# A gated convolution block on eight cores: one projection in three split passes, and a convolution's first tap moved to PSUM

## The chip, the cores and the metric

The kernel runs on all 8 cores of one Trainium2 chip, as one launch. The time is the device time of the slowest core in microseconds (us). A core has a matrix engine (TensorE, PE in the profile; PEld is its weight loads), a vector engine (VectorE, DVE), an activation engine (ScalarE, ACT), a third elementwise engine (GpSimd, POOL), and a sync engine (SyncE, SP) that issues all the DMA transfers here.

## The reference

The input x is (4, 128, 128, 512) in float32: batch, channels C, rows F, time T. One block is computed:

```
y   = x * rsqrt(mean_c(x^2) + 1e-6) * g_norm          # over the 128 channels
ab  = w_in (512x128) @ y + b_in;  a, b = halves of 256 channels
y   = a * sigmoid(b)                                   # 256 channels
y   = depthwise 3x3 conv(y, w_dw) + b_dw               # rows padded 1/1, time padded 2/0
y   = silu(y)
out = x + w_out (128x256) @ y + b_out
```

## The kernel before

**Split of the work.** Each core takes one batch element and one half of the rows: 64 output rows (`HALF`) of 512 time steps for 128 channels, with one row of overlap. The lower half is handed over with its rows reversed, so that every core runs the same program. Work goes by pairs of rows: 32 pairs (`PAIRS`) and 33 fronts (`FRONTS`, a front is the two rows that a step reads in). A front has four units, for each of its rows `r` and each of the two halves of 128 hidden channels: `h = 0` (called z0 or block half here) and `h = 1` (z1 or tap half).

**The stages of a front m.** SP loads two rows of x (`load`). ACT squares them (`square`), PE adds the squares over the channels (`sum_squares`), DVE writes the mean (`mean_squares`), SP gathers the 1024 means over the partitions (`gather_ms`), POOL raises them to the power of minus one half (`inverse_rms`), SP writes them to DRAM (`send_rinv`) and reads them back broadcast over the partitions (`spread_rinv`). POOL multiplies (`normalise`), ACT rounds the product to the float32r format (`xn_high`), and POOL subtracts to get the remainder (`xn_low`). PE multiplies with the input weights in three passes, low weights by high data, high by high, high by low (`three_pass`, called by `project_in`), first for b and then for a. ACT makes the sigmoid of b from a Tanh and an Identity (`sigmoid`), and DVE forms a times that (`gate`).

**Two ways to convolve.** The half h = 0 is convolved on PE: SP moves the channels to another layout (`move_y`), ACT and POOL split them (`block_high`, `block_low`), PE runs 12 matmuls in each of four groups (`conv`), ACT applies Silu (`silu_block`) and SP moves the result back (`move_z`). The half h = 1 is convolved by nine taps on whole rows: ACT does the first one, a scaled copy (`first_tap`, line 434), into the SBUF tile `z1`, and DVE adds the other eight in order (`tap(m, 0)` to `tap(m, 7)`, line 579). The first of these eight reads `z1`, the middle ones read and write the PSUM tile `p_tap`, and the last, `tap(m, 7)`, writes `z1`. ACT then applies Silu (`silu_taps`, line 445) into `s1`.

**The output projection.** `project_out(m, r)` (lines 706 and 708) multiplies `s1` by the second half of `wout` and `z0` by the first half, both in float32, into one PSUM bank; a float32 product shows as two MATMUL records. DVE adds the bias and x (`add_residual`, line 592) and SP stores.

**What sets the order.** Every engine runs one queue that is written out by hand; semaphores join them. In step s of the steady part the queues run as follows.

- ACT: silu_taps(s-3), sigmoid(s,0), silu_block(s-2,0), xn_high(s+1), sigmoid(s,1), silu_block(s-2,1), sigmoid(s,2), silu_block(s-2,2), square(s+3), sigmoid(s,3), block_high(s), silu_block(s-2,3), first_tap(s-1).
- DVE: add_residual(s-4,1), mean_squares(s+2), tap(s-2,0), gate(s,0), taps 1 and 2, gate(s,1), tap 3, gate(s,2), taps 4 and 5, add_residual(s-3,0), tap 6, gate(s,3), tap(s-2,7).
- POOL: normalise(s+1), inverse_rms(s+2), xn_low(s+1), block_low(s).
- PE: project_in(s,0), conv(s-2,0), project_in(s,1), conv(s-2,1), project_in(s,2), conv(s-2,2), project_out(s-3,0), project_in(s,3), conv(s-2,3), project_out(s-3,1), sum_squares(s+3).
- SP: gather_ms(s+2), store(s-4), load(s+4), move_y(s,0), send_rinv(s+2), move_y(s,1), spread_rinv(s+2), move_z(s-2).

Ahead of the steps stand hand-written queues for the first fronts. There ACT has `square(4)` in front of `sigmoid(1, 0)`, and `blocks_high(1)` in front of `block_high(0)`; SP issues `load(4)` last of all.

## Time and profile before

| | us |
|---|---|
| median of 3 runs | 564.87 (564.2 to 564.92) |
| the profiled execution | 563.79 |
| its span, slowest core (core 5) | 562.0 |
| spans of the other cores | 557.0 to 560.1 |
| PE busy | 514.3 (92%) |
| DVE busy | 510.9 (91%) |
| ACT busy | 405.4 (72%) |
| POOL busy | 282.3 (50%) |
| DMA engines, share of the span | 59.4% |

The span runs from the first to the last instruction. Busy times are sums over the span; matmuls are pipelined and their ends modelled, so for PE the distance between starts tells more than the busy time. In the timelines a row is the start, the duration, the engine, the line, the operation with output and inputs, and in brackets the idle time before it with what ended it. Two instructions in a row on ACT or DVE overlap by some tenths of a microsecond, so the next start comes before the end of a row.

### The profile page before, as it was taken

The numbers are of one execution on the slowest core, as the hardware profiler recorded it, in microseconds if no ns is written. First come the engines' busy times: TensorE is split into PE (matmuls) and PEld (weight loads), VectorE is DVE, ScalarE is ACT, GpSimd is POOL, SyncE is SP. The second block draws the span as 40 slices with busy tenths as digits, with TensorE's granted clock in tenths as the row PEclk, the third lists the DMA queues.
The fourth block names the chain that finished last, engine by engine and source line by source line (L and its number), as shares of the span: only waits on it lengthen the run. The fifth ranks groups of instructions, "written<-read, shape, count | busy, mean of one in ns | idle before, by whom it ended". The sixth has DMA issues, their size and how long they took to land.

```text
span 562.0 us, 8624 instructions; the slowest of 8 cores (557.0 to 562.0 us)
## 1 busy us (share of the span) xinstructions
PE 514.3 (92%) x2836; PEld 387.9 (69%) x2836; DVE 510.9 (91%) x552; ACT 405.4 (72%) x563; POOL 282.3 (50%) x140
## 2 busy tenths in 40 slices
PE   2435899999999999999999999999999999999995
PEld 0222777777777877777777778777777777877771
DVE  2642799999999999999999999999999999999993
ACT  3324688877878777887777787787887777877750
POOL 3504466555555566665455555666555555554110
PEclk9977799999999999999999999999999999999997
DMA  7362457666666667666566667676666666554423
GB/s 161 95 150 37 99 129 170 173 154 182 151 168 171 187 178 160 180 171 180 153 172 158 164 179 186 154 187 174 176 172 161 149 177 168 145 136 127 113 75 112
DMA packets 62576, 86.20 MB, mean 153 GB/s; under 512 B 15940, under 2 KB 49348, under 8 KB 62532
## 3 DMA queue, kind: packets, MB, share of 16 engines
q1 hardware_dynamic: 62532, 85.65, 59.4%
q8 instruction: 23, 0.38, 0.3%
q14 instruction: 21, 0.17, 0.1%
HBM read 34.50 MB, written 16.91 MB: 91 GB/s over the span
## 4 chain that ended last, share of the span: by engine, by line
DVE 62%; issue 24%; PE 5%; POOL 5%; DMA 2%; ACT 2%; SPq 1%; DVEq 0%; POOLq 0%
DVE p_tap L579 38%; DVE y L564 14%; DVE z L579 6%; DVE xr L592 3%; PE p_blk L689 1%; POOL yb_lo L344 1%; DMA xr<-x 1%; POOL xn L329 1%; POOL block_lo L350 1%; POOL rinv L321 1%; SPq L269 1%; PE p_o L706 1%; DMA ms_sb<-ms_row 1%; ACT sig L400 1%; PE p_o L708 1%
## 5 line engine op out<-in xcount | busy, mean ns | idle before, releaser
L579 DVE SCALAR_TENSOR_TENSOR p_tap<-y,wdw,p_tap 128x1024 f32<-128x1024 f32 (+1 forms) x200 | 247.2, 1239 | 2.4
L344 POOL TENSOR_TENSOR yb_lo<-yb,yb_hi 128x1024 fp32r<-128x1024 f32 x33 | 72.2, 2187 | 212.0 <-ACT yb_hi L411 212.0
L689 PE MATMUL p_blk<-yb_hi,block_lo 128*128 128x256 f32 x500 | 141.7, 283 | 10.3 <-POOL yb_lo L344 10.3
L689 PE MATMUL p_blk<-yb_hi,block_hi 128*128 128x256 f32 x500 | 141.5, 283 | 0.0
L689 PE MATMUL p_blk<-yb_lo,block_hi 128*128 128x256 f32 x500 | 141.4, 283 | 0.0
L564 DVE SCALAR_TENSOR_TENSOR y<-p_a,bin_sb,sig 128x512 f32<-128x512 f32 x130 | 96.9, 746 | 23.4 <-ACT sig L403 20.7
L400 ACT ACTIVATE sig<-p_b,bin_half 128x512 f32<-128x512 f32 x125 | 85.5, 684 | 40.8 <-PE p_b L645 40.8
L689 PEld LDWEIGHTS p_blk<-yb_hi,block_lo 128*128 128x128 f32 x500 | 95.0, 190 | 17.4 <-issue 8.7
L689 PEld LDWEIGHTS p_blk<-yb_hi,block_hi 128*128 128x128 f32 x500 | 95.1, 190 | 5.3
L403 ACT ACTIVATE sig<-sig,half 128x512 f32<-128x512 f32 x130 | 94.2, 725 | 4.2
L689 PEld LDWEIGHTS p_blk<-yb_lo,block_hi 128*128 128x128 f32 x500 | 95.3, 191 | 0.0
L423 ACT ACTIVATE zb<-p_blk,bblk 128x256 f32<-128x256 f32 x125 | 58.6, 469 | 35.3 <-PE p_blk L689 27.3
L645 PE MATMUL p_b<-xn_hi,win_lo 128*128 128x512 f32 x125 | 66.6, 533 | 18.5 <-ACT sig L400 11.0
L579 DVE SCALAR_TENSOR_TENSOR p_tap<-y,wdw,z 128x1024 f32<-128x1024 f32 (+1 forms) x40 | 81.1, 2045 | 0.0
L321 POOL TENSOR_TENSOR rinv<-ms_sb,neg_half 128x8 f32<-128x8 f32 x33 | 58.3, 1768 | 35.9 <-DMA ms_sb<-ms_row 35.9
L329 POOL TENSOR_TENSOR xn<-xr,rinv_b 128x1024 f32<-128x1024 f32 x30 | 73.3, 2444 | 0.1
L336 POOL TENSOR_TENSOR xn_lo<-xn,xn_hi 128x1024 fp32r<-128x1024 f32 x30 | 72.1, 2404 | 2.2 <-ACT xn_hi L389 2.2
L706 PE MATMUL p_o<-s,wout 128*128 128x512 f32 x124 | 64.9, 605 | 3.6 <-ACT s L445 3.4
L708 PE MATMUL p_o<-z,wout 128*128 128x512 f32 x124 | 64.2, 600 | 0.0
L445 ACT ACTIVATE s<-z,bdw_sb 128x1024 f32<-128x1024 f32 x32 | 39.7, 1240 | 26.0 <-DVE z L579 26.0
L645 PE MATMUL p_a<-xn_hi,win_lo 128*128 128x512 f32 x130 | 52.5, 404 | 0.6 <-DVE y L564 0.6
L645 PE MATMUL p_a<-xn_hi,win_hi 128*128 128x512 f32 x130 | 52.0, 400 | 0.0
(73 smaller groups left out, 685.4 us busy)
## 6 DMA issues: line engine op xcount, KB each, us to landing
yb<-y SPq DMA_DIRECT2D x132, 128.0 KB, 3.5
xr<-x SPq DMA_DIRECT2D x32, 512.0 KB, 6.4
rinv_b<-rinv_dram SPq DMA_DIRECT2D x32, 512.0 KB, 4.0
z<-zb SPq DMA_DIRECT2D x128, 128.0 KB, 2.7
out<-xr SPq DMA_DIRECT2D x28, 512.0 KB, 3.4
out<-xr SPq DMA_DIRECT2D x8, 256.0 KB, 2.6
ms_sb<-ms_row SPq DMA_DIRECT2D x33, 4.0 KB
rinv_dram<-rinv SPq DMA_DIRECT2D x33, 4.0 KB, 4.5
```

The costliest lines, as they stand in the source:

```text
L321: nc.gpsimd.tensor_tensor(rinv[:, m % 2, :], ms_sb[:, m % 2, :], neg_half[:, :], ALU.pow).then_inc(rinv_ready, 1)
L329: nc.gpsimd.tensor_tensor(xn[:, :], front(m), rinv_b[:, m % 2, :], ALU.mult).then_inc(xn_ready, 1)
L336: nc.gpsimd.tensor_tensor(xn_lo[:, m % 2, :], xn[:, :], xn_hi[:, m % 2, :].bitcast(fp32), ALU.subtract).then_inc(xn_lo_ready, 1)
L344: nc.gpsimd.tensor_tensor(yb_lo[:, s, :, 1:1 + TB], yb[:, :, :], yb_hi[:, s, :, 1:1 + TB].bitcast(fp32), ALU.subtract).then_inc(yb_lo_read ...
L400: nc.scalar.activation(s, b_bank(n)[:, :], ACT.Tanh, bias=bin_half[:, HB + h:HB + h + 1], scale=0.5).then_inc(tanh_ready, 1)
L403: nc.scalar.activation(s, s, ACT.Identity, bias=half[:, 0:1], scale=0.5).then_inc(sig_ready, 1)
L564: nc.vector.scalar_tensor_tensor(out=y, in0=a, scalar=bin_sb[:, h:h + 1], in1=s, op0=ALU.add, op1=ALU.mult).then_inc(y_ready, 1)
L579: last = nc.vector.scalar_tensor_tensor(out=after[:, r:r + n, :], in0=y1[:, at:at + n, kw:kw + T], scalar=wdw[:, kh * KW + kw:kh * KW + kw ...
L645: ins = nc.tensor.matmul(psum, w, v, start=i == 0, stop=i == len(todo) - 1)
L689: last = nc.tensor.matmul(conv_bank(n), w[:, g, dp, dj, :], v[:, (m + dp) % BLOCK_SLOTS, g, dj:dj + TB], start=i == 0, stop=i == len(todo) ...
L706: nc.tensor.matmul(bank, wout[:, 1, :], s1[:, m % 2, r, :, :], start=True, stop=False)
L708: nc.tensor.matmul(bank, wout[:, 0, :], z0[:, m % 2, PH * r:PH * (r + 1), :], start=False, stop=True).then_inc(p_o_ready, 1)
```

## The change

The diff does these things.

- `project_out`: the product of the h = 1 half goes in three float32r passes over split halves, with `wout_hi`, `wout_lo` made once on DVE, and `s1_hi` made by ACT (`s1_high`) and `s1_lo` by POOL (`s1_low`) in each step. The z0 product stays in float32.
- `first_tap` writes `p_tap` in PSUM instead of `z1`. All of the taps now read `p_tap`. As there is one `p_tap`, `first_tap(m)` waits until the last tap of pair m-1 is done.
- `s1_high(s-3)` stands on ACT between `silu_block(s-2, 0)` and `xn_high(s+1)`; `s1_low(s-3)` stands on POOL between `normalise(s+1)` and `inverse_rms(s+2)`.
- The queues at the head are reordered on SP, POOL, ACT and DVE.

```diff
@@ SP, head @@
             load(2)
             gather_ms(0)
+            gather_ms(1)
             load(3)
-            gather_ms(1)
             send_rinv(0)
+            spread_rinv(0)
+            send_rinv(1)
             gather_ms(2)
-            send_rinv(1)
-            spread_rinv(0)
             spread_rinv(1)
+            load(4)
+            gather_ms(3)
             send_rinv(2)
-            gather_ms(3)
             spread_rinv(2)
             send_rinv(3)
             move_y(0, 0)
             move_y(0, 1)
             spread_rinv(3)
-            load(4)
@@ POOL @@
+            def s1_low(m):
+                if not valid(m, PAIRS):
+                    return
+                pool.wait_ge(s1_hi_ready, m + 1)
+                nc.gpsimd.tensor_tensor(s1_lo[:, m % 2, :, :, :], s1[:, m % 2, :, :, :],
+                                        s1_hi[:, m % 2, :, :, :].bitcast(fp32), ALU.subtract
+                                        ).then_inc(s1_lo_ready, 1)
...
             inverse_rms(2)
+            inverse_rms(3)
             blocks_low(0)
-            inverse_rms(3)
             block_low(0)
+            normalise(3)
             blocks_low(1)
-            normalise(3)
             block_low(1)
...
                 normalise(s + 1)
+                s1_low(s - 3)
                 inverse_rms(s + 2)
@@ ACT, first_tap @@
-                if m >= 2:
-                    act.wait_ge(z1_ready, m - 1)
+                if m >= 1:
+                    act.wait_ge(tap_done, len(TAPS) * m)
                 kh, kw = FIRST
                 for r, at, n in tap_runs(m, kh):
-                    last = nc.scalar.activation(z1[:, m % 2, r:r + n, :], y1[:, at:at + n, kw:kw + T], ACT.Copy,
+                    last = nc.scalar.activation(p_tap[:, r:r + n, :], y1[:, at:at + n, kw:kw + T], ACT.Copy,
                                                 scale=wdw[:, kh * KW + kw:kh * KW + kw + 1])
@@ ACT, silu_taps and s1_high @@
                 if m >= 2:
-                    act.wait_ge(p_o_ready, ROWS * (m - 1))
+                    act.wait_ge(s1_lo_ready, m - 1)
...
+            def s1_high(m):
+                if not valid(m, PAIRS):
+                    return
+                act.wait_ge(z1_ready, m + 1)
+                if m >= 2:
+                    act.wait_ge(p_o_ready, ROWS * (m - 1))
+                nc.scalar.activation(s1_hi[:, m % 2, :, :, :], s1[:, m % 2, :, :, :], ACT.Copy
+                                     ).then_inc(s1_hi_ready, 1)
@@ ACT, head and steps @@
             xn_high(2)
-            square(4)
             sigmoid(1, 0)
             sigmoid(1, 1)
-            blocks_high(1)
+            square(4)
             block_high(0)
             sigmoid(1, 2)
+            blocks_high(1)
             first_tap(0)
...
                 silu_block(s - 2, 0)
+                s1_high(s - 3)
                 xn_high(s + 1)
@@ DVE, tap @@
-                z = z1[:, m % 2, :, :]
-                before, after = z if i == 0 else p_tap, z if i == len(TAPS) - 1 else p_tap
+                after = p_tap
+                if i == len(TAPS) - 1:
+                    after = z1[:, m % 2, :, :]
+                    if m >= 2:
+                        dve.wait_ge(z1_ready, m - 1)
@@ PE, project_out @@
-                pe.wait_ge(z1_ready, m + 1)
+                pe.wait_ge(s1_lo_ready, m + 1)
...
-                nc.tensor.matmul(bank, wout[:, 1, :], s1[:, m % 2, r, :, :], start=True, stop=False)
+                for w, s in ((wout_lo, s1_hi), (wout_hi, s1_hi), (wout_hi, s1_lo)):
+                    nc.tensor.matmul(bank, w[:, :], s[:, m % 2, r, :, :], start=w is wout_lo, stop=False)
                 pe.wait_ge(z_moved, Z_MOVES * (m + 1))
                 nc.tensor.matmul(bank, wout[:, 0, :], z0[:, m % 2, PH * r:PH * (r + 1), :], start=False, stop=True
```

DVE's queue at the head is reordered too: `normalise(0)`, `xn_low(0)` and `gate(0, 0)` each come one place earlier, and the blocks of weights built for the second half of the filter (`build_blocks(*, 1, *)`) are interleaved otherwise with the gates.

## Rows read from the trace of the kernel before

**Rows 1.** Busy time by engine in a stretch: PE, PEld, DVE, ACT, POOL, clock, DMA, GB/s.

```profile
300.00:400.00 100.00, 100.00 (x564) 75.17 (x563) 99.54 (x101) 79.41 (x110) 54.03 (x25) 1.00 0.64 167
```

**Rows 2.** Timeline of DVE, 306 to 322 us.

```profile
306.00 1.26 DVE L579 SCALAR_TENSOR_TENSOR z<-y,wdw,p_tap 128x1024 f32<-128x1024 f32 x1
...
308.18 2.41 DVE L579 SCALAR_TENSOR_TENSOR p_tap<-y,wdw,z 128x1024 f32<-128x1024 f32 x1
310.50 0.74 DVE L564 SCALAR_TENSOR_TENSOR y<-p_a,bin_sb,sig 128x512 f32<-128x512 f32 x1
...
313.68 0.74 DVE L564 SCALAR_TENSOR_TENSOR y<-p_a,bin_sb,sig 128x512 f32<-128x512 f32 x1
...
321.21 1.27 DVE L579 SCALAR_TENSOR_TENSOR z<-y,wdw,p_tap 128x1024 f32<-128x1024 f32 x1
```

**Rows 3.** Timeline of POOL in the same step.

```profile
307.09 2.41 POOL L329 TENSOR_TENSOR xn<-xr,rinv_b 128x1024 f32<-128x1024 f32 x1
310.40 1.67 POOL L321 TENSOR_TENSOR rinv<-ms_sb,neg_half 128x8 f32<-128x8 f32 x1 [0.91 <-DMA ms_sb<-ms_row]
...
320.52 2.19 POOL L344 TENSOR_TENSOR yb_lo<-yb,yb_hi 128x1024 fp32r<-128x1024 f32 x1 [6.07 <-ACT yb_hi L411]
```

**Rows 4.** Timeline of ACT, 303 to 313 us.

```profile
303.82 1.05 ACT L411 ACTIVATE yb_hi<-yb 128x1024 fp32r<-128x1024 f32 x1
304.77 0.45 ACT L423 ACTIVATE zb<-p_blk,bblk 128x256 f32<-128x256 f32 x1
305.13 1.14 ACT L434 ACTIVATE z<-y,wdw 128x1024 f32<-128x1024 f32 x1
307.29 1.24 ACT L445 ACTIVATE s<-z,bdw_sb 128x1024 f32<-128x1024 f32 x1 [1.03 <-DVE z L579]
308.42 0.69 ACT L400 ACTIVATE sig<-p_b,bin_half 128x512 f32<-128x512 f32 x1
309.14 0.72 ACT L403 ACTIVATE sig<-sig,half 128x512 f32<-128x512 f32 x1
...
311.98 0.72 ACT L403 ACTIVATE sig<-sig,half 128x512 f32<-128x512 f32 x1
```

**Rows 5.** Timeline of PE, 309 to 317 us.

```profile
309.75 0.40 PE L645 MATMUL p_b<-xn_hi,win_lo 128*128 128x512 f32 x1
...
311.13 0.29 PE L689 MATMUL p_blk<-yb_hi,block_lo 128*128 128x256 f32 x1
...
315.43 1.02 PE L706 MATMUL p_o<-s,wout 128*128 128x512 f32 x2
316.29 1.02 PE L708 MATMUL p_o<-z,wout 128*128 128x512 f32 x2
```

**Rows 6.** DMA issues, 100 to 500 us: count, KB each, median us to landing.

```profile
rinv_b<-rinv_dram SPq DMA_DIRECT2D x26, 512.0 KB, 3.9
...
rinv_dram<-rinv SPq DMA_DIRECT2D x26, 4.0 KB, 4.7
```

**Rows 7.** Timeline of DVE: last taps of the first pair and of the last but one.

```profile
72.80 1.27 DVE L579 SCALAR_TENSOR_TENSOR z<-y,wdw,p_tap 128x1024 f32<-128x1024 f32 x1
...
537.44 1.27 DVE L579 SCALAR_TENSOR_TENSOR z<-y,wdw,p_tap 128x1024 f32<-128x1024 f32 x1
```

**Rows 8.** Timeline of ACT at the head.

```profile
30.24 1.06 ACT L389 ACTIVATE xn_hi<-xn 128x1024 fp32r<-128x1024 f32 x1 [1.48 <-DVE xn L531]
39.78 1.06 ACT L380 ACTIVATE xsq<-xr 128x1024 f32<-128x1024 f32 x1 [8.48 <-DMA xr<-x]
...
41.45 0.72 ACT L403 ACTIVATE sig<-sig,half 128x512 f32<-128x512 f32 x1
...
45.48 1.06 ACT L450 ACTIVATE block_hi<-zb 128x1024 fp32r<-128x1024 f32 x1 [1.98 <-DVE zb L521]
```

**Rows 9.** Timeline of DVE at the head.

```profile
42.27 0.75 DVE L564 SCALAR_TENSOR_TENSOR y<-p_a,bin_sb,sig 128x512 f32<-128x512 f32 x1 [7.00 <-ACT sig L403]
```

**Rows 10.** The chain that ended last, ten microseconds from its end.

```profile
551.92 2.07 PE p_o L706 x2
```

More of the change, by code:

```diff
@@ L120, in conv_block @@
         wout = sb("wout", [128, HB, 128])
+        wout_hi = sb("wout_hi", [128, 128], f32r)
+        wout_lo = sb("wout_lo", [128, 128], f32r)
         wdw = sb("wdw", [128, KH * KW])
@@ L150, in conv_block @@
         s1 = sb("s1", [128, 2, ROWS, PH, TB])
+        s1_hi = sb("s1_hi", [128, 2, ROWS, PH, TB], f32r)
+        s1_lo = sb("s1_lo", [128, 2, ROWS, PH, TB], f32r)
         def front(m):
@@ L182, in conv_block @@
         first_done, tap_done, z1_ready = sem("first_done"), sem("tap_done"), sem("z1_ready")
+        wout_ready = sem("wout_ready")
+        s1_hi_ready, s1_lo_ready = sem("s1_hi_ready"), sem("s1_lo_ready")
         p_o_ready, o_ready = sem("p_o_ready"), sem("o_ready")
@@ L512, in prepare_weights @@
                                         ).then_inc(win_ready, 1)
+                link(nc.vector.tensor_copy(wout_hi[:, :], wout[:, 1, :]))
+                nc.vector.tensor_tensor(wout_lo[:, :], wout[:, 1, :], wout_hi[:, :].bitcast(fp32), ALU.subtract
+                                        ).then_inc(wout_ready, 1)
             def build_blocks(fi, dp, dj):
@@ L580, in tap @@
                         out=after[:, r:r + n, :], in0=y1[:, at:at + n, kw:kw + T],
-                        scalar=wdw[:, kh * KW + kw:kh * KW + kw + 1], in1=before[:, r:r + n, :],
+                        scalar=wdw[:, kh * KW + kw:kh * KW + kw + 1], in1=p_tap[:, r:r + n, :],
                         op0=ALU.mult, op1=ALU.add)
@@ L602, in _ @@
             mean_squares(3)
+            normalise(0)
             build_blocks(1, 0, 0)
-            normalise(0)
+            xn_low(0)
             build_blocks(1, 0, 1)
-            xn_low(0)
             normalise(1)
+            gate(0, 0)
             xn_low(1)
-            gate(0, 0)
+            gate(0, 1)
             normalise(2)
-            gate(0, 1)
+            build_blocks(0, 1, 0)
             xn_low(2)
-            build_blocks(0, 1, 0)
+            gate(1, 0)
             build_blocks(0, 1, 1)
-            gate(1, 0)
+            gate(1, 1)
             build_blocks(1, 1, 0)
-            gate(1, 1)
             build_blocks(1, 1, 1)
@@ L697, in project_out @@
                 n = ROWS * m + r
-                pe.wait_ge(z1_ready, m + 1)
+                pe.wait_ge(s1_lo_ready, m + 1)
                 if n == 0:
+                    pe.wait_ge(wout_ready, 1)
                     pe.wait_ge(tanh_ready, FILL)
```

## The prediction

> **What bounds the kernel now.** I read the busy times of a stretch first. Between 300 and 400 us PE and DVE both work all the time, ACT four fifths, POOL half [rows 1]. So the step is set by DVE or PE, and a cut on one of them is worth no more than the room on the other. The chain of waits runs mostly through DVE's taps, so I took DVE's timeline next. From the last tap of the first pair to that of the last but one, 30 steps take 537.44 - 72.80 = 464.6 us, 15.49 us each [rows 7]. This is the number that everything hangs on.
>
> Then I laid POOL's timeline beside it. The first of DVE's taps reads two SBUF tiles and lasts 2.41 us against 1.27 for the last one. POOL's `normalise` ran from 307.09 to 309.50; the tap began at 308.18 and ended at 310.59, 1.09 after POOL's end [rows 2, 3]. It waits for POOL and then takes about 1.1. That wait lies in DVE's full queue.
>
> Last I read ACT's timeline, for what it has to do between DVE's last tap and the second gate of the next step, and whether that has room [rows 4]. It has: the second Identity ends at 311.98 + 0.72 = 312.70, and gate(s,1) starts at 313.68. The room is 0.98 us. ACT's 79% busy hides that this one stretch is nearly tight.
>
> **The change, part by part.**
>
> *First tap through PSUM, on DVE.* tap(m,0) then reads one SBUF tile and one PSUM tile, as its neighbours do, and lasts about 1.3 in place of 2.41 or more. DVE's queue gets at least 1.1 us shorter in each step. Alone this would be worth up to PE's room.
>
> *Three passes on PE.* Six matmuls of 512 columns take 311.13 - 309.75 = 1.38, so one is 0.23; the float32 product is 316.29 - 315.43 = 0.86 [rows 5]. Per row it is 3 x 0.23 = 0.69 instead of 0.86, so 0.34 less in the two rows of a step. PE's pace can be 15.49 - 0.34 = 15.15 at best, if it never waits now.
>
> *ACT, where the cost is.* Two things join ACT's queue between DVE's last tap and gate(s,1). `first_tap` used to run before the last tap ended (305.13, while `silu_taps` starts at 307.29). Now it must wait for that tap, because it overwrites `p_tap`, and it stands ahead of `silu_taps`. And `s1_high` stands ahead of `xn_high`. I add up the new loop from the start of one last tap to the next, by distances between starts where ACT only goes on to its next instruction (duration less 0.10, as yb_hi lasts 1.05 and is followed after 0.95) [rows 2, 4]:
>  - last tap to ACT's start: 307.29 - 306.00 = 1.29
>  - first_tap: 1.14 - 0.10 = 1.04 (new here)
>  - silu_taps: 308.42 - 307.29 = 1.13
>  - Tanh of unit 0: 309.14 - 308.42 = 0.72; Identity: 0.72 - 0.10 = 0.62
>  - silu_block: 305.13 - 304.77 = 0.36
>  - s1_high, a copy of the form of yb_hi: 0.95 (new here)
>  - xn_high, the same form: 0.95
>  - Tanh of unit 1: 0.72; Identity 0.72, and 0.10 from its end to the gate (41.45 + 0.72 to 42.27 at the head [rows 8, 9]): 0.82
>  - gate(s,1) to the next last tap, DVE with no wait inside: 321.21 - 313.68 = 7.53
>
> Sum 16.13 us, against 15.49 now: +0.64 a step. The other way through this loop, from the first Identity to gate(s,0) and through two taps, is 1.29 + 1.04 + 1.13 + 0.72 + 0.82 + (313.68 - 310.50) + 7.53 = 15.71, so it does not decide. What DVE saves in its first tap becomes waiting for the sigmoid, some 2 us a step. PE at 15.15 also has room, and so its three passes are worth nothing in the steady part. ACT itself is not full: it is in the loop, not the bound by its load.
>
> Unknown here is only the copy from SBUF to PSUM on ACT, which no row shows. Below, it costs no less than the plain copy of the same size, 0.95; above, no more than DVE's pass over the same size, 1.27. I take the value of the SBUF copy with a scale, 1.04. That is 16.04 to 16.36 for the step.
>
> The row for Tanh out of PSUM (0.69) is slightly shorter than the Identity within SBUF (0.72), so PSUM is at least not slow for ACT [rows 4]. The Trainium skill goes further (ScalarE: Activation LUTs, Step-by-step: what each stage is for): ScalarE writes PSUM faster than SBUF. [...]
>
> *POOL.* `s1_low` has the form of yb_lo, 2.19 [rows 3]. POOL has the time. But it stands ahead of `inverse_rms`, whose result goes through two DMAs to the next `normalise`, and SP has `move_y(s,1)` queued behind `send_rinv`, so that the second half of the y moves goes later too; I cost that at nothing, as block_high(s), which waits for it, stands behind sigmoid(s,3), late in ACT's step. From the start of s1_low: 2.19 + 1.67 + 4.7 + 3.9 [rows 3, 6] + about 0.3 of handing over = 12.8, and normalise 2.41 makes 15.2. With 1.07 from s1_high to s1_low, xn_high of the next step can start 16.3 after s1_high; the loop asks for it after 16.13 + 0.95 = 17.1. Room 0.8, so I cost it at nothing; a rival below takes it away. The extra wait before the matmuls of project_out is covered: they stand after three groups of conv.
>
> *New DVE work at the head* (wout_hi, wout_lo): two small passes while DVE waits for DMA. Nothing.
>
> *The head.* ACT stood 8.48 us before `square(4)`, waiting for the fifth x load, with `sigmoid(1,0)` queued behind it; it ran only at 39.78 + 1.06 - 0.10 = 40.74. xn_high(2) was over at 31.30 [rows 8]. With the load issued earlier and the square behind two sigmoids, sigmoid(1,0) can follow xn_high(2): 40.74 - 31.30 = 9.4 us at most. blocks_high(1) with its wait, 1.98 + 1.06 - 0.10 = 2.9, leaves the way of block_high(0), on which POOL, the y moves and the first conv wait. Against it, the fourth load and three small DMAs now go behind other things on SP, and I take 0.9 off. Head: -11.4 (bounds -8 and -12.3).
>
> *The end.* After the last tap there is now s1_high 1.05 and s1_low 2.19 between Silu and the projection at 551.92 [rows 10], +3.3 with handing over; minus 0.3 for the passes, plus 0.3 for the first tap that waits in the last pair: +3.3.
>
> **Sum**: span 562.0 - 11.4 + 30 x 0.64 (19.2) + 3.3 = 573.1. The profiled execution was 563.79, 1.8 over its span, and the median of the runs shown is 564.87, 1.1 more: 573.1 + 2.9 = 576.0 us, slower by 2.0%.
>
> **Rivals.**
>  - *The matrix engine sets the pace, and it is faster.* If the ACT stretch does not bind, DVE's shorter tap counts until PE is full at 15.15. Then 562.0 - 11.4 - 30 x 0.34 + 3.3 = 543.7, and with 2.9 it is 546.6. For it: DVE and PE are the full engines and both lose work. Against it: the loop above from last tap to gate(s,1) is 8.60, and may be at most 15.15 - 7.53 = 7.62; half of the two added instructions would have to vanish. Chance 0.12.
>
>    The Trainium skill says (SBUF — State Buffer, Who interferes with whom) that a DVE instruction with two SBUF inputs is locked out while GpSimd reads, and one with one such input is not. By that rule the first tap is free of POOL after the change, and the rule alone would speak for this rival; the trace agrees on the lock, by the 1.09 us above.
>  - *POOL and its two DMAs.* If both landings together take 10.1 in place of 8.6, normalise is late for xn_high. This makes a loop over two steps, (16.3 + 1.5 + 15.2) / 2 = 16.5, with 15.2 the way from xn_high to the next s1_high. 576 + 30 x 0.37 = 587. For it: the landings vary, and the DMA engines are busy 0.64 [rows 1]. Against it: sends then come later behind the x load. Chance 0.10.
>  - *The head gives nothing*, since the later loads or gathers take the place of the wait removed: 576 + 11 = 587. Chance 0.04.
>  - *Gain and loss cancel*: a step of 15.77 gives 565. It needs a copy to PSUM of 0.7 us. Chance 0.04.
>
> **How the numbers follow.** The forecast has 0.70, with its own range of 570 to 584 (copy to PSUM -3 and +7, head +3 and -1, scatter). The 8-in-10 range reaches on to the two rivals at 587 and leaves out the faster one: 568 to 588. About 0.2% is what a measurement of this kernel can tell from no change. Faster by more than that is 0.13, within it 0.04, slower 0.83.
>
> **What would show it.** Right: DVE's busy share falls to about 0.90, with waits of gates for the Identity (line 403 before), over 1 us in each step; the first tap has 1.3; last taps lie about 16.1 apart; PE shows gaps ahead of p_b, since it waits for the Tanh; first_tap starts within 0.1 of the last tap's end, with silu_taps right behind it; the first conv starts some 11 us earlier. Wrong: last taps 15.2 apart and PE without gaps (first rival); ACT waiting for POOL's xn (second); a wait for an x load or a gather ahead of the first gates (third). What would make it wrong at the root is a shorter way of ACT from the last tap to gate(s,1) than 8.6.

## Result and the profile after

The changed kernel takes 581.5 us in the median. The kernel before took 564.89 beside it on the same chip. The ratio is 1.0284, 95% interval 1.0252 to 1.0315: slower by 2.8%. One of the changed kernel's four executions took 615.54 us, with one die at a lower granted clock, and does not enter the ratio. The prediction said 576.0, range 568 to 588, slower by 2.0%. The profiled execution took 581.26 with a span of 579.5 on core 5; the other cores have 575.2 to 579.2.

Busy time, share of the span and number of instructions by engine, and the engines' shares of the chain that ended last, in the changed kernel:

```profile
span 579.5 us, 8879 instructions; the slowest of 8 cores (575.2 to 579.5 us)
PE 516.7 (89%) x2900; PEld 402.0 (69%) x2900; DVE 484.7 (84%) x554; ACT 430.8 (74%) x595; POOL 352.8 (61%) x172
...
DVE 38%; DMA 20%; ACT 20%; issue 13%; SPq 4%; PE 2%; POOL 2%; POOLq 0%; DVEq 0%; ACTq 0%
```

DVE's busy time is 26 us lower. What went is mainly the waiting for POOL inside its first tap, which the trace counts as busy. In the chain ACT holds 20%; before it held 2%, and DVE 62%. The same stretch as in [rows 1], with the same columns:

```profile
300.00:400.00 100.00, 95.89 (x551) 75.47 (x552) 88.07 (x95) 81.19 (x114) 67.67 (x32) 1.00 0.61 162
```

PE fell from 100.00 to 95.89 and DVE from 99.54 to 88.07, at the same granted clock of 1.00. No engine is full. Nor was DVE's 99.54 all work: in 28 of 29 steps of the kernel before, the first tap (or its first half, where it comes in two pieces) ended 1.09 us (or 0.56) after POOL's `normalise`, whenever that was. DVE was waiting there, though it shows as busy. PE shows no idle time in this stretch. A kernel in which no engine is full is set by a loop of waits, and that loop can be read from the timelines. DVE, one step from last tap to last tap, with the idle time in brackets:

```profile
325.04 1.27 DVE L610 SCALAR_TENSOR_TENSOR z<-y,wdw,p_tap 128x1024 f32<-128x1024 f32 x1
...
327.56 1.29 DVE L610 SCALAR_TENSOR_TENSOR p_tap<-y,wdw,p_tap 128x1024 f32<-128x1024 f32 x1 [0.26 <-ACT p_tap L449]
330.11 0.75 DVE L592 SCALAR_TENSOR_TENSOR y<-p_a,bin_sb,sig 128x512 f32<-128x512 f32 x1 [1.26 <-ACT sig L418]
330.77 2.61 DVE L610 SCALAR_TENSOR_TENSOR p_tap<-y,wdw,p_tap 128x1024 f32<-128x1024 f32 x2
333.70 0.75 DVE L592 SCALAR_TENSOR_TENSOR y<-p_a,bin_sb,sig 128x512 f32<-128x512 f32 x1 [0.32 <-DMA yb<-y]
...
341.24 1.27 DVE L610 SCALAR_TENSOR_TENSOR z<-y,wdw,p_tap 128x1024 f32<-128x1024 f32 x1
```

ACT in the same step:

```profile
326.40 1.12 ACT L449 ACTIVATE p_tap<-y,wdw 128x1024 f32<-128x1024 f32 x1 [1.68 <-DVE z L610]
327.46 1.23 ACT L460 ACTIVATE s<-z,bdw_sb 128x1024 f32<-128x1024 f32 x1
328.60 0.67 ACT L415 ACTIVATE sig<-p_b,bin_half 128x512 f32<-128x512 f32 x1
329.30 0.72 ACT L418 ACTIVATE sig<-sig,half 128x512 f32<-128x512 f32 x1
329.92 0.46 ACT L438 ACTIVATE zb<-p_blk,bblk 128x256 f32<-128x256 f32 x1
330.28 1.05 ACT L469 ACTIVATE s_hi<-s 128x1024 fp32r<-128x1024 f32 x1
331.23 1.05 ACT L404 ACTIVATE xn_hi<-xn 128x1024 fp32r<-128x1024 f32 x1
332.18 0.67 ACT L415 ACTIVATE sig<-p_b,bin_half 128x512 f32<-128x512 f32 x1
332.88 0.72 ACT L418 ACTIVATE sig<-sig,half 128x512 f32<-128x512 f32 x1
```

The first tap lasts 1.29 where it took 2.41 [rows 2]. Then DVE waits 1.26 at gate(s,0) (330.11) for the Identity that ends at 329.30 + 0.72 = 330.02. From 326.40 to gate(s,1) ACT never stops, and `first_tap` and `s1_high` stand in that stretch. The step is 341.24 - 325.04 = 16.20, against 15.49 in [rows 7].

One bracket misleads. At gate(s,1) (333.70) the trace names the DMA `yb<-y`. A gate waits at most for y moves of two fronts back, which are over long before, while the Identity ended at 332.88 + 0.72 = 333.60. In 28 of 30 steps gate(s,1) starts 0.09 after the end of that Identity; before, the distance was 0.66 to 1.51 in 29 of 30. A releaser is inferred from whichever semaphore moved last; the constant distance tells which event it was.

The span is 17.5 longer. It goes to four places, read from the last taps of the first pair (64.66), the last but one (552.03) and the last (564.79), against 72.80, 537.44 and 549.34 before:

| part | before | after | difference |
|---|---|---|---|
| to the first last tap | 72.80 | 64.66 | -8.1 |
| 30 steps | 464.6 | 487.4 | +22.7 |
| the last pair | 11.90 | 12.76 | +0.9 |
| from the last tap to the end | 12.7 | 14.7 | +2.0 |

### The profile page after: what moved, and what is told of

Same layout as the page of the kernel before. It is cut to its first block, busy times and chain, and to the rows that moved or that the text cites. A ratio compares the mean times of both kernels' runs of the same rounds, so it can differ in the third digit from the quotient of the medians.

```text
span 579.5 us, 8879 instructions; the slowest of 8 cores (575.2 to 579.5 us)
## 1 busy us (share of the span) xinstructions
PE 516.7 (89%) x2900; PEld 402.0 (69%) x2900; DVE 484.7 (84%) x554; ACT 430.8 (74%) x595; POOL 352.8 (61%) x172
## 4 chain that ended last, share of the span: by engine, by line
DVE 38%; DMA 20%; ACT 20%; issue 13%; SPq 4%; PE 2%; POOL 2%; POOLq 0%; DVEq 0%; ACTq 0%
DVE p_tap L610 16%; DVE y L592 13%; DMA yb<-y 12%; DVE z L610 5%; ACT s L460 5%; DMA z<-zb 4%; ACT sig L418 4%; ACT sig L415 4%; SPq L260 3%; ACT s_hi L469 3%; DVE xr L623 2%; ACT xn_hi L404 2%; ACT zb L438 2%; DMA ms_sb<-ms_row 1%; DMA rinv_dram<-rinv 1%
## 5 line engine op out<-in xcount | busy, mean ns | idle before, releaser
L610 DVE SCALAR_TENSOR_TENSOR p_tap<-y,wdw,p_tap 128x1024 f32<-128x1024 f32 (+1 forms) x240 | 289.6, 1213 | 13.5 <-ACT p_tap L449 11.1
L358 POOL TENSOR_TENSOR s_lo<-s,s_hi 128x1024 fp32r<-128x1024 f32 x32 | 76.4, 2388 | 77.0 <-ACT s_hi L469 77.0
L720 PEld LDWEIGHTS p_blk<-yb_hi,block_lo 128*128 128x128 f32 x500 | 95.3, 191 | 15.4 <-POOL yb_lo L350 5.6
L676 PE MATMUL p_b<-xn_hi,win_lo 128*128 128x512 f32 x125 | 70.4, 564 | 28.4 <-ACT sig L415 22.1
L449 ACT ACTIVATE p_tap<-y,wdw 128x1024 f32<-128x1024 f32 (+1 forms) x40 | 37.3, 945 | 40.6 <-DVE z L610 40.6
L327 POOL TENSOR_TENSOR rinv<-ms_sb,neg_half 128x8 f32<-128x8 f32 x33 | 54.7, 1659 | 18.0 <-DMA ms_sb<-ms_row 18.0
L676 PEld LDWEIGHTS p_b<-xn_hi,win_lo 128*128 128x128 f32 x125 | 23.7, 189 | 60.5 <-issue 59.2
```

What stands on the lines that cost most here:

```text
L358: nc.gpsimd.tensor_tensor(s1_lo[:, m % 2, :, :, :], s1[:, m % 2, :, :, :], s1_hi[:, m % 2, :, :, :].bitcast(fp32), ALU.subtract).then_inc( ...
L610: last = nc.vector.scalar_tensor_tensor(out=after[:, r:r + n, :], in0=y1[:, at:at + n, kw:kw + T], scalar=wdw[:, kh * KW + kw:kh * KW + kw ...
L676: ins = nc.tensor.matmul(psum, w, v, start=i == 0, stop=i == len(todo) - 1)
L720: last = nc.tensor.matmul(conv_bank(n), w[:, g, dp, dj, :], v[:, (m + dp) % BLOCK_SLOTS, g, dj:dj + TB], start=i == 0, stop=i == len(todo) ...
```

## Experiments

Theory: the step is a loop of 8.6 us of ACT work from DVE's last tap to gate(s,1) and 7.5 of DVE work from there to the next last tap; the two instructions added to ACT's part are the loss. Rivals: PE, POOL with its DMAs, or DVE sets the step. All kernels below compute everything, except e5, which leaves out the product of the split halves `wout_lo` and `s1_hi`. Each ratio is against the kernel before on the same chip.

**e3, the first tap alone.** The kernel before, with only `first_tap` and `tap` as in the changed kernel.

```diff
-                if m >= 2:
-                    act.wait_ge(z1_ready, m - 1)
+                if m >= 1:
+                    act.wait_ge(tap_done, len(TAPS) * m)
...
-                    last = nc.scalar.activation(z1[:, m % 2, r:r + n, :], y1[:, at:at + n, kw:kw + T], ACT.Copy,
+                    last = nc.scalar.activation(p_tap[:, r:r + n, :], y1[:, at:at + n, kw:kw + T], ACT.Copy,
```

> The kernel before with one part of the change: the first tap goes to p_tap and waits for the last tap of the pair before; projection in float32, old head, no s1_high. My theory: first_tap ahead of silu_taps makes the way through gate(s,0) 15.78 against 15.49 before, although DVE's first tap gets shorter by over 1 us: 564.9 + 30 x 0.29 + 0.9 in the last pair = 574 to 575 us. Rival, DVE's load sets the step: it gets faster, down to PE's pace of 15.3 to 15.4, 560 to 563 us.

Measured: 576.57 us, ratio 1.0239 (1.0202 to 1.0277). Steps 15.78, as expected, and 16.10 in every fourth, which I had left out; so the ratio is above the 1.016 to 1.018 that I had expected. DVE of this kernel:

```profile
312.40 1.27 DVE L582 SCALAR_TENSOR_TENSOR z<-y,wdw,p_tap 128x1024 f32<-128x1024 f32 x1
...
317.48 0.75 DVE L564 SCALAR_TENSOR_TENSOR y<-p_a,bin_sb,sig 128x512 f32<-128x512 f32 x1 [1.27 <-ACT sig L403]
...
320.66 0.74 DVE L564 SCALAR_TENSOR_TENSOR y<-p_a,bin_sb,sig 128x512 f32<-128x512 f32 x1
...
328.20 1.27 DVE L582 SCALAR_TENSOR_TENSOR z<-y,wdw,p_tap 128x1024 f32<-128x1024 f32 x1
```

Here gate(s,1) (320.66) does not wait. The loop closes through gate(s,0): 5.08 from last tap to gate(s,0), then 10.72 of DVE work, 15.80. That is the "other way" that the prediction put at 15.71. So the edit that frees DVE of 1.1 us makes the kernel slower by itself: what it freed was a wait.

**e4, the three passes alone.** The changed kernel with the old head and the first tap in `z1` again.

```diff
                 for r, at, n in tap_runs(m, kh):
-                    last = nc.scalar.activation(p_tap[:, r:r + n, :], y1[:, at:at + n, kw:kw + T], ACT.Copy,
+                    last = nc.scalar.activation(z1[:, m % 2, r:r + n, :], y1[:, at:at + n, kw:kw + T], ACT.Copy,
```

> The kernel before with the other part: three passes, s1_high and s1_low as in the changed kernel, but the first tap in z1 ahead of the last tap of the pair before; old head. My theory: s1_high adds 0.95 to a stretch that had 0.98 of room, so the step stays at 15.5 and only the end gets 2 us longer: 566 to 568 us. Rival, s1_high or s1_low by itself is what costs (ACT's or POOL's load, the longer way to the projection): 575 us or more.

Measured: 575.67 us, ratio 1.022 (1.0187 to 1.0252). A miss: I had expected a loss at the end alone. The first last tap comes 1.4 later, the 30 steps take 15.76 in the mean instead of 15.49 (+8.1), and the end takes 2.6 more, together the 12.1 by which the span is longer (574.1). Most steps take 15.4 to 16.2, one takes 17.06. The first tap is not the reason: with its two forms it takes 2.66 us a step, and 2.64 before. Between 200 and 500 us DVE is busy 294.1 instead of 298.6. The difference is 4.5 us of waits at gates that before does not have, 0.24 a step of the 0.27. They all stand in three steps, those from 280.14, 343.20 and 406.19, with 0.57 at gate(s,0) and 0.94 at gate(s,1) in each. ACT ahead of the second of them, and DVE's gate(s,1) in it:

```profile
342.25 1.06 ACT L426 ACTIVATE yb_hi<-yb 128x1024 fp32r<-128x1024 f32 x1 [0.67 <-DMA yb<-y]
...
343.57 1.14 ACT L449 ACTIVATE z<-y,wdw 128x1024 f32<-128x1024 f32 x1
...
351.46 0.75 DVE L592 SCALAR_TENSOR_TENSOR y<-p_a,bin_sb,sig 128x512 f32<-128x512 f32 x1 [0.94 <-ACT sig L418]
```

`block_high` stops for the y moves, by 0.67 to 0.75 ahead of these three steps and by 0.90 and 2.11 ahead of the two earlier ones with such waits (153.85 and 89.60); in all other steps it stops by 0.58 at most. `first_tap` then starts only after DVE's last tap (343.20), `silu_taps` is later too, and both gates wait for their sigmoids. The moves are late because SP issues `move_y(s,1)` 10.7 after the last tap here in the median, and 9.4 before: it stands behind `send_rinv`, which waits for `inverse_rms`, which now has `s1_low` in front. This is the queue that the prediction put at nothing. The order of these events is in the trace; no run of these passes with `s1_low` elsewhere shows how much of the loss it is.

**e1, the old head.** The changed kernel with the four head queues of before, on SP, POOL, ACT and DVE.

```diff
             xn_high(2)
+            square(4)
             sigmoid(1, 0)
             sigmoid(1, 1)
-            square(4)
+            blocks_high(1)
             block_high(0)
```

> The changed kernel with the four hand-written queues at the head (SP, POOL, ACT, DVE) put back as they were before; the steady steps are those of the changed kernel. My theory: the first last tap comes 8.1 us earlier in the changed kernel (64.66 against 72.80), and that is all that the head does, so this kernel takes 581.5 + 8 = 589 to 590 us, with last taps still 16.20 apart. Rival, the head's gain is given back later in the changed kernel or its order delays the steps: about 581.5 or less, and another distance between last taps.

Measured: 590.97 us, ratio 1.0489 (1.0455 to 1.0523). First last tap at 73.41 instead of 64.66; steps 16.20 and 16.39, the same. The new head is worth about 9 us (8.75 at the first last tap, 8.6 in the span; the two ratios would make it 11.6) and does not touch the steps.

**e5, one pass less on PE.** No low times high pass.

```diff
-                for w, s in ((wout_lo, s1_hi), (wout_hi, s1_hi), (wout_hi, s1_lo)):
+                for w, s in ((wout_hi, s1_hi), (wout_hi, s1_lo)):
```

> The changed kernel without the first of the three passes (low weights by high data is left out, so the z1 product is less exact). 0.46 us less on PE in each step. My theory, PE has room in the steady steps: last taps stay 16.20 apart, and only the end gains about 0.8 us: ratio to the kernel before 1.027, 580 to 581 us at 564.9. Rival, PE's load (or the extra passes) sets the step: up to 30 x 0.46 = 14 us less, 567 us.

Measured: 581.01 us, ratio 1.0287 (1.0269 to 1.0305), steps 16.20. PE has 0.46 a step less to do and the step stays. PE does not set it.

**e6 and e7, a dose of ACT time.** An extra copy of 128x512 on ACT to a tile that nobody reads: in e6 inside the stretch, in e7 outside.

```diff
                 s1_high(s - 3)
+                extra(s - 3)
                 xn_high(s + 1)
...
                 silu_block(s - 2, 2)
+                extra(s - 3)
                 square(s + 3)
```

The first of the two places is e6, the second e7.

> The changed kernel with one more ACT copy in each step, 128x512 into a tile that nobody reads, put between s1_high and xn_high, so in the stretch from DVE's last tap to gate(s,1). It lasts 0.63 and moves the next start by 0.54. My theory: the step grows by 0.53 to 0.55, to 16.74, 31 x 0.54 = 17 us more: 1.058 of the kernel before, 598 us at 564.9. Rival, another chain sets the step (PE, POOL's way): the step grows by less, or by more if POOL's way to the y moves takes over.

> The same extra ACT copy, put between silu_block(s-2,2) and square(s+3), behind the stretch. My theory: ACT waits there for p_b (0.8 us in the trace of the changed kernel), so the step stays at 16.20 and the time within 0.5 us of the changed kernel, 1.028 of the kernel before. Rival, ACT's load sets the step: the same +17 us as with the early copy.

Measured: e6 597.07 us, 1.057 (1.0545 to 1.0596), steps 16.74. e7 581.81 us, 1.0302 (1.0284 to 1.032), steps 16.21. ACT of e6 with the copy:

```profile
304.95 1.05 ACT L471 ACTIVATE s_hi<-s 128x1024 fp32r<-128x1024 f32 x1
305.90 0.62 ACT L479 ACTIVATE spare<-s 128x512 f32<-128x512 f32 x1
306.42 1.05 ACT L406 ACTIVATE xn_hi<-xn 128x1024 fp32r<-128x1024 f32 x1
```

The copy holds ACT for 306.42 - 305.90 = 0.52, and the step grows by 0.54. The same work a few instructions later costs nothing. This is the strongest evidence for the theory: what ACT does between the last tap and gate(s,1) enters one to one, what it does elsewhere does not enter.

**e2, the copy behind sigmoid(s,1).** The evident repair.

```diff
                 silu_block(s - 2, 0)
-                s1_high(s - 3)
                 xn_high(s + 1)
                 sigmoid(s, 1)
+                s1_high(s - 3)
                 silu_block(s - 2, 1)
```

> The changed kernel with one edit: s1_high goes behind sigmoid(s,1) on ACT. My theory, the stretch of ACT from DVE's last tap to gate(s,1) sets the step: 0.95 leaves that way, and the next longest way decides, through gate(s,0): 5.06 (measured from last tap to gate(s,0)) + 3.18 + 7.54 = 15.78 against 16.20, 30 steps of -0.42, 568 to 569 us. Rival, POOL and its two DMAs set the step: s1_low starts about 2 us later and xn_high wants its data 1 us earlier, so the step gets longer, 585 or more. Rival, PE or DVE sets it by its load: no change, 581.5.

Measured: 617.74 us, ratio 1.0976 (1.093 to 1.1022), most steps 17.44 to 17.51, 17.52 in the mean: a miss of the large kind. POOL, then SP, then ACT of the step (for SP the time is that of issuing, in rows of the kernel's DMA lines):

```profile
314.88 2.38 POOL L358 TENSOR_TENSOR s_lo<-s,s_hi 128x1024 fp32r<-128x1024 f32 x1 [3.45 <-ACT s_hi L469]
317.22 1.64 POOL L327 TENSOR_TENSOR rinv<-ms_sb,neg_half 128x8 f32<-128x8 f32 x1
```

```profile
311.71 1.29 SPq L251 DMA_DIRECT2D yb<-y  x2
318.88 0.33 SPq L225 DMA_DIRECT2D rinv_dram<-rinv  x1
319.30 1.18 SPq L251 DMA_DIRECT2D yb<-y  x2
```

```profile
305.74 1.06 ACT L426 ACTIVATE yb_hi<-yb 128x1024 fp32r<-128x1024 f32 x1 [2.09 <-DMA yb<-y]
```

A later `s1_high` makes `s1_low` later; `inverse_rms` stands behind it on POOL; `send_rinv` waits for that on SP, and `move_y(s,1)` stands behind the send. So half of the y moves is issued only at 319.30, 14.7 after the last tap (15.1 in the median). `block_high` finds its DMA not landed, and ACT stands 1.8 to 2.1 us ahead of `first_tap` in every step between 200 and 500 us; the row above is that of the step before. The prediction named this queue and put it at nothing. In the changed kernel these moves are issued 11.4 after the last tap, and `block_high` stops by 0.14 in the mean and 0.91 at most, ahead of a `first_tap` that waits for the last tap anyway. Some microseconds later it is part of the bound.

**e8b, the low part later too.** e2, and `s1_low` behind `inverse_rms` on POOL.

```diff
                 normalise(s + 1)
-                s1_low(s - 3)
                 inverse_rms(s + 2)
+                s1_low(s - 3)
```

> The kernel of the second experiment (s1_high behind sigmoid(s,1)) with s1_low behind inverse_rms(s+2) on POOL as well. That experiment had steps of 17.45, not 15.78: there s1_high 2 us later made s1_low, inverse_rms and send_rinv later, and on SP move_y(s,1) is queued behind send_rinv, so block_high on ACT waited 2.1 us for the y moves, with first_tap behind it. If that is the cause, inverse_rms ahead of s1_low frees SP early, and the step becomes the 15.78 of the way through gate(s,0): 568 to 570 us at 564.9, ratio 1.006 to 1.010. Rival, s1_low or s1_high late is what costs (the projection waits, or xn_low comes late): it stays above 16.2.

Measured: 578.38 us, ratio 1.0226 (1.0188 to 1.0265), steps 16.06, and 16.24 in every fourth. One swap on POOL gives back 39 us of e2's time (42 by the two ratios), and `block_high` does not stop at all, which confirms the way through SP. But 568 to 570 was expected, a miss: the step is not the 15.78 of e3. DVE of this kernel:

```profile
305.15 1.27 DVE L610 SCALAR_TENSOR_TENSOR z<-y,wdw,p_tap 128x1024 f32<-128x1024 f32 x1
315.52 0.75 DVE L592 SCALAR_TENSOR_TENSOR y<-p_a,bin_sb,sig 128x512 f32<-128x512 f32 x1 [0.18 <-ACT sig L418]
321.22 1.27 DVE L610 SCALAR_TENSOR_TENSOR z<-y,wdw,p_tap 128x1024 f32<-128x1024 f32 x1
```

and ACT's instructions ahead of that gate:

```profile
312.68 1.04 ACT L469 ACTIVATE s_hi<-s 128x1024 fp32r<-128x1024 f32 x1
313.63 0.46 ACT L438 ACTIVATE zb<-p_blk,bblk 128x256 f32<-128x256 f32 x1
313.99 0.68 ACT L415 ACTIVATE sig<-p_b,bin_half 128x512 f32<-128x512 f32 x1
314.69 0.72 ACT L418 ACTIVATE sig<-sig,half 128x512 f32<-128x512 f32 x1
```

The copy now stands ahead of sigmoid(s,2). The loop closes through gate(s,2), a third way: 315.52 - 305.15 = 10.37 on ACT without a stop, and 5.70 on DVE, 16.07. Behind gate(s,2) there is less DVE work left than behind gate(s,1), so the same ACT work costs nearly as much there.

**e9, Silu and copy behind sigmoid(s,1).** e8b, with `silu_taps` moved too.

```diff
-                silu_taps(s - 3)
                 sigmoid(s, 0)
                 silu_block(s - 2, 0)
-                s1_high(s - 3)
                 xn_high(s + 1)
                 sigmoid(s, 1)
+                silu_taps(s - 3)
+                s1_high(s - 3)
                 silu_block(s - 2, 1)
```

> The order of the fourth experiment of this series (s1_low behind inverse_rms), and on ACT both silu_taps and s1_high stand behind sigmoid(s,1), so that neither gate(s,0) nor gate(s,1) waits for them. That experiment had steps of 16.06 and not 15.78, and its trace shows gate(s,2) starting 0.1 after its Identity. My reading: there is a third way of nearly the same length, from the last tap through all that stands ahead of sigmoid(s,2) on ACT, 10.37 to gate(s,2), and 5.69 from there to the next last tap. This kernel leaves the same instructions ahead of sigmoid(s,2), so its step stays at 16.06, ratio 1.022 to 1.026. Rival, the way through gate(s,0) or gate(s,1) was still what set 16.06: then 15.2 to 15.5, ratio 0.995 to 1.005.

Measured: 610.37 us, ratio 1.0836 (1.0819 to 1.0853), steps 17.30: a miss. The third way again, and longer:

```profile
316.75 0.75 DVE L592 SCALAR_TENSOR_TENSOR y<-p_a,bin_sb,sig 128x512 f32<-128x512 f32 x1 [1.98 <-ACT sig L418]
```

gate(s,2) comes 11.59 after the last tap (305.16), and the next last tap 5.69 behind it: 17.28. That is 1.2 more than in e8b with the same instructions ahead of the gate. ACT's row for the first silu_block in that stretch has a stop of 0.68 for the DMA `z<-zb`, which the changed kernel does not have there. Most steps add a stop of 0.2 for PE's `p_b` ahead of sigmoid(s,0); in the step shown `first_tap` comes in two pieces instead, and ACT goes on 1.33 after its start, not 1.06.

**e10, the first tap as a DVE multiply.** `first_tap` leaves ACT; DVE writes `p_tap` itself. `s1_low` stands behind `inverse_rms`.

```diff
+                        last = nc.vector.tensor_scalar(p_tap[:, r:r + n, :], y1[:, at:at + n, f:f + T],
+                                                       wdw[:, k:k + 1], None, ALU.mult)
```

> The changed kernel with first_tap taken off ACT: DVE makes it with a tensor_scalar from y1 into p_tap, right ahead of tap(m,0); and s1_low stands behind inverse_rms on POOL. All three ways of ACT get 1.06 shorter: through gate(s,0) 14.7, gate(s,1) 16.20 - 1.06 = 15.14, gate(s,2) 15.1. DVE gets about 1.0 more, from last tap to gate(s,1) 1.18 + 0.66 + 0.33 + 1.0 + 1.2 + 0.66 + 2.5 = 7.55, with 7.54 behind it 15.1. PE's pace is 15.15. So the step is 15.15 to 15.35, 30 steps of -0.9 against the changed kernel: 552 to 557 us at 564.9, ratio 0.977 to 0.986, faster than both kernels. Rival, the DVE instruction waits for POOL as the old first tap did, or PE's own waits come up: 15.5 or more, ratio 0.99 or more.

Measured: 563.45 us, ratio 1.0004 (0.9993 to 1.0015), steps 15.64 in the mean, where 15.15 to 15.35 was expected: a miss. The same time as before, and 2.7% less than the changed kernel by the two ratios. DVE:

```profile
330.76 1.27 DVE L601 SCALAR_TENSOR_TENSOR z<-y,wdw,p_tap 128x1024 f32<-128x1024 f32 x1
...
332.94 1.28 DVE L591 TENSOR_SCALAR p_tap<-y,wdw 128x1024 f32<-128x1024 f32 x1
334.26 1.29 DVE L601 SCALAR_TENSOR_TENSOR p_tap<-y,wdw,p_tap 128x1024 f32<-128x1024 f32 x1
...
338.91 0.75 DVE L578 SCALAR_TENSOR_TENSOR y<-p_a,bin_sb,sig 128x512 f32<-128x512 f32 x1 [0.19 <-ACT sig L418]
```

Two things took what was expected. The multiply holds DVE for 334.26 - 332.94 = 1.32, where I had counted on about 1.0, so that DVE is nearly full again (busy 295.4 of 300 between 200 and 500 us). And with `first_tap` off ACT the stretch still binds in most steps, by little: in 19 of 30 gate(s,1) starts 0.09 after its Identity, having waited 0.12 a step in the mean over all 30. ACT is no longer without a stop there; it waits 0.4 to 0.5 for PE's `p_blk` ahead of the first silu_block in nearly all steps. What the lock cost before, the extra instruction costs now.

**e11, e10 with the copy behind sigmoid(s,1).** The edit is that of e2.

> As the kernel with DVE's first tap, and s1_high behind sigmoid(s,1). If ACT's way through gate(s,1) still binds there, this is faster by up to 0.1 a step, 3 us; if DVE or PE sets the step, it is the same within 1 us. Rival, s1_high 2 us later makes the projection wait for s1_low: slower by 0.2 a step or more.

Measured: 573.0 us, ratio 1.0174 (1.016 to 1.0188), most steps 16.02 to 16.08: a miss, as it is slower and not for the reason that the rival gave. The third way once more. In 28 of 30 steps gate(s,2) starts 0.10 after its Identity, for which it has waited 0.34 in the mean; that is 10.3 to 10.4 after the last tap in most steps, and the next last tap follows 5.69 later. ACT has a stop of 0.63 to 0.69 for `z<-zb` on the way in every steady step.

**e12, the new head alone.** The kernel before with the head queues of the changed kernel, and nothing else.

```diff
@@ ACT, head @@
             xn_high(2)
-            square(4)
             sigmoid(1, 0)
             sigmoid(1, 1)
-            blocks_high(1)
+            square(4)
             block_high(0)
             sigmoid(1, 2)
+            blocks_high(1)
```

> This is the kernel before with the four head queues of the changed kernel and nothing else: z1 tap, float32 projection, old steady loop. My theory is that the head is worth about 8 us by itself (the first last tap fell from 72.80 to 64.66, and the changed kernel with the old head took 9 us more), and that it adds to the loop without touching it: first last tap near 64.8, steps 15.49 as before, end as before, so about 556 us, a ratio of 0.983 to 0.988, faster than both kernels. Rival: the loads and gathers moved ahead only shift waiting, and the loop without the changed kernel's ACT stretch falls behind again in its first steps (an x load or a gather late for step 3 to 5), since it now runs at the faster pace from earlier on: then the first steps are longer than 15.6 and the ratio is above 0.993.

Measured: 553.97 us, ratio 0.9828 (0.9806 to 0.9851). It beats both kernels: 1.7% under before, 4.4% under the changed one by the two ratios. The last taps of its first two pairs:

```profile
63.61 1.27 DVE L579 SCALAR_TENSOR_TENSOR z<-y,wdw,p_tap 128x1024 f32<-128x1024 f32 x1
79.04 1.27 DVE L579 SCALAR_TENSOR_TENSOR z<-y,wdw,p_tap 128x1024 f32<-128x1024 f32 x1
```

The first last tap comes 9.2 earlier than before, and the steps take 15.46 (15.49 before). So the head is the one good part of the change. As ratios, e3, e4 and e12 multiply to 1.0239 x 1.022 x 0.9828 = 1.0284, which is that of the whole. In part this is chance: the loop parts of e3 and e4 are 0.38 and 0.27 a step, 0.65 together, and the whole has 0.76.

## Why the prediction was right, and where it was off

**The loop from last tap through ACT to gate(s,1)** was right as a mechanism. By the starts of the step shown above, its terms are 1.36 to ACT's start (1.29 predicted), first_tap 1.06 (1.04), silu_taps 1.14 (1.13), Tanh 0.70 and Identity 0.62 (0.72, 0.62), silu_block 0.36 (0.36), s1_high 0.95 (0.95), xn_high 0.95 (0.95), Tanh 0.70 and Identity to gate 0.82 (0.72, 0.82), and 7.54 on DVE (7.53): 16.20 against 16.13. The only term off by more than 0.02 is the first, DVE's last tap plus the handing over, 0.07 short. The step was taken at 16.13 throughout. e6 and e7 show that the terms enter as said, and e3 that the other way is 15.80.

**The 30 steps** cost 22.7, not 19.2. Of the 3.5 missing, 30 x 0.07 = 2.1 is the term above. The prediction left out that `first_tap` comes in two pieces in every fourth step, which makes it 16.39: 7 x 0.19 = 1.3. One step of 16.55, in which gate(s,1) starts 0.44 after the Identity, gives 0.35; its cause is open. The last of the 30 is 15.78, 0.4 less.

**The copy to PSUM** was put between 0.95 and 1.27 with 1.04 as the value; it holds ACT for 1.06. The Trainium skill says (ScalarE: Activation LUTs, Step-by-step: what each stage is for) that ScalarE writes PSUM faster than SBUF. Here the same operation lasts 1.12 into PSUM and 1.14 into SBUF [rows 4]: the trace agrees in sign, by 0.02 us, and that decides nothing.

**DVE's first tap**, 1.3 predicted: 1.29. `normalise` on POOL ran from 310.28 to 312.70 in one step while the first tap ran from 311.00 to 312.29, and neither grew. The Trainium skill (SBUF — State Buffer, Who interferes with whom) has a DVE instruction with two SBUF inputs contend with a GpSimd instruction that reads SBUF, and one with a single SBUF input not; the trace agrees, with 1.29 beside 2.41 [rows 2].

**PE** was costed at nothing while it waits. Three passes start 0.23 to 0.24 apart, as forecast, and PE shows the foretold gaps ahead of p_b:

```profile
303.13 0.40 PE L739 MATMUL p_o<-s_hi,wout_lo 128*128 128x512 f32 x1
303.37 0.40 PE L739 MATMUL p_o<-s_hi,wout_hi 128*128 128x512 f32 x1
303.60 0.40 PE L739 MATMUL p_o<-s_lo,wout_hi 128*128 128x512 f32 x1
...
316.44 0.47 PE L676 MATMUL p_b<-xn_hi,win_lo 128*128 128x512 f32 x1 [0.52 <-ACT sig L415]
```

e5 shows that the passes on PE do not matter in the changed kernel. The first rival, 546.6, needed the ACT stretch not to bind, and it does. The prediction had seen the wait for POOL, but still counted DVE as full; of its 99.54, more than 1 us a step was that wait, so there was less to win than it seemed.

**POOL and its DMAs** stayed inside their room in the changed kernel; e2, e4 and e8b show how near the edge it is. The reason given for the zero, that `block_high` stands late in ACT's step, did not hold: it does stop for the y moves, by up to 0.91 us in the changed kernel and by 1.9 a step in e2. That this cost nothing in the changed kernel is luck: `first_tap`, behind it on ACT, had come to wait for the last tap. `rinv_dram` landed in 1.4 us in the median of the same stretch, where I had taken 4.7 [rows 6], so the room was larger than the 0.8 of the sum. The expected DVE share of 0.90 came as 0.88.

**The head** is the step of the prediction that failed in size: -11.4 was forecast, with bounds -8 and -12.3, and -8.1 came at the first last tap. The sum was 9.4 for sigmoid(1,0), 2.9 for blocks_high(1), and 0.9 against them. I had let sigmoid(1,0) follow xn_high(2) at 31.30, where it stood before. But xn_high(2) itself moved, as the row of ACT shows:

```profile
32.70 1.06 ACT L404 ACTIVATE xn_hi<-xn 128x1024 fp32r<-128x1024 f32 x1 [4.05 <-DVE xn L559]
33.67 0.67 ACT L415 ACTIVATE sig<-p_b,bin_half 128x512 f32<-128x512 f32 x1
...
44.16 1.06 ACT L474 ACTIVATE block_hi<-zb 128x1024 fp32r<-128x1024 f32 x1 [4.51 <-DVE zb L549]
```

and the rows of DVE ahead of them:

```profile
31.45 1.22 DVE L559 TENSOR_TENSOR xn<-xr,rinv_b 128x1024 f32<-128x1024 f32 x1 [1.94 <-DMA rinv_b<-rinv_dram]
...
36.28 1.37 DVE L549 TENSOR_TENSOR zb<-eye,wblk 32x128 f32<-32x128 f32 x6
...
38.46 5.66 DVE L549 TENSOR_TENSOR zb<-eye,wblk 32x128 f32<-32x128 f32 x6
```

`normalise(2)` waits for `spread_rinv(2)`, and the new order on SP puts the fifth x load ahead of `send_rinv(2)` and that spread. The send goes out at 21.89 instead of 20.16 and the spread at 26.16 instead of 21.59; I take the order for the reason, no run isolates it. xn_high(2) starts at 32.70 instead of 30.24 [rows 8], and the sigmoid behind it at 33.67 instead of 40.75: 7.1 won. With the 0.9 set aside, 8.5 had been forecast, so 1.4 is lost here. `block_high(0)` starts at 37.27 instead of 46.44, 9.2 won where the sum had 11.4: another 0.8 is lost, since `square(4)` still stands ahead of it with 0.94, which the prediction left out. The first conv starts 9.0 earlier, not some 11. The last 1.1 of the missing 3.3 lies behind `block_high(0)` and is not of the head queues: e12, which has the same ones, reaches its first last tap at 63.61, 1.05 before the changed kernel.

The six `zb` builds that take 1.37 elsewhere last 5.66, so that blocks_high(1) (44.16) waits 4.51 for them. It has left the way of `block_high(0)`, but POOL's `blocks_low(1)` waits for it until 45.30, and the first conv (49.94) waits for what POOL does next.

**The end**: last pair and end together cost 2.9, forecast 3.3.

So the sum 562.0 - 8.1 + 22.7 + 2.9 = 579.5 has one term 3.3 off and one 3.5 off, both on the same side, 6.4 with the end. Of this 0.9 does not show in the time, as the median lies 2.0 over the profiled span here and 2.9 had been added: 581.5 against 576.0.

## What to carry to other kernels

Before you take work off a full engine, add up the loop that the next wait closes, by distances between starts: here DVE looked full, at 99.54 of 100, and had a neighbour, ACT, with 0.98 us of room in one stretch, which its average of 79% did not show. See first whether the full engine works or waits: an instruction that always ends at a fixed distance from another engine's is waiting. Work on an engine in order costs what lies between the event that starts the stretch and each of the gates that leave it, so moving it past one gate needs the sum through the next gate too. When an instruction is moved, follow it through every queue behind it: one swap on POOL was worth about 40 us here, by way of a DMA that stood behind another on SP.

## What the hardware showed unexpectedly

- Six small DVE operations with two SBUF inputs took 5.66 us instead of 1.37 while POOL ran `yb_lo` (38.39 to 40.57) and `normalise` (40.53 to 42.95), both of which read SBUF. From the first build to the end of `normalise` are 4.49 us, and the six took 4.29 longer than elsewhere: they got almost nothing done until POOL stopped.
- The wait between DVE and POOL goes both ways. In the six steps (one of the kernel before, five of e4) in which DVE's first tap with two SBUF inputs began before `normalise`, the tap ended 2.26 before it, and `normalise` took 3.4 to 3.5 us instead of 2.41.
- A DVE multiply by a scalar from SBUF into PSUM, 128x1024, lasts 1.28 us, as long as the multiply and add with a second input beside it (1.28 to 1.29); an instruction that waits for it starts 1.31 to 1.32 after it. Leaving out the second input saved nothing.
- `rinv_dram`, 4 KB, lands in 1.4 us in the median in the seven kernels in which `s1_low` stands ahead of `inverse_rms` (the changed one, e1, e2, e4 to e7), and in 3.1 to 5.1 us in the seven others. The send goes out later in the first seven. What it meets there or misses was not tested.
